# Output projection two cells after its transposes, and staging by DMA instead of GpSimd copies, in an attention kernel on one core

**Profile.** One profiled execution on the slowest core, in us unless ns is written; L12 is line 12 of the kernel. 1 busy time (PEld: TensorE's weight loads), 2 busy tenths in 40 slices (PEclk: granted clock), 3 DMA queues, 4 the chain that ended last, 5 costly groups with the idle time before them and its releaser, 6 DMA issues. The chain is left out here.

```text
span 4129.3 us, 64931 instructions
## 1 busy us (share of the span) xinstructions
PE 3151.2 (76%) x23502; PEld 1165.0 (28%) x23502; DVE 3288.4 (80%) x2998; ACT 3677.3 (89%) x2304; POOL 1381.6 (33%) x913
## 2 busy tenths in 40 slices
PE   6777777777777777777777777777777777777658
PEld 3432222222222222222222222222222222222124
DVE  4768888888888888888888888888888888888736
ACT  5569999999999999999999999999999999999955
POOL 2413333333333333333333333333333233333332
PEclk9889999999999999999999999999999999999979
DMA  2000000000000000000000000000000000000001
GB/s 58 1 1 1 1 0 0 0 0 0 0 0 0 0 0 0 0 0 0 0 0 0 0 0 0 0 0 0 0 0 0 0 0 0 0 0 0 1 1 41
DMA packets 17052, 10.68 MB, mean 3 GB/s; under 512 B 240, under 2 KB 16624, under 8 KB 17008
## 3 DMA queue, kind: packets, MB, share of 16 engines
q1 hardware_dynamic: 17008, 10.11, 0.9%
HBM read 5.91 MB, written 4.19 MB: 2 GB/s over the span
## 5 line engine op out<-in xcount | busy, mean ns | idle before, releaser
L838 ACT ACTIVATE ex<-st 128x2048 f32<-128x2048 f32 x1920 | 3474.6, 1896 | 263.3 <-PE att_psum L921 228.5
L921 PE MATMUL att_psum<-ex,v_now 128*32 128x512 f32 x16384 | 2013.7, 612 | 778.4 <-ACT ex L838 738.2
L921 PEld LDWEIGHTS att_psum<-ex,v_now 128*32 128x32 f32 x16384 | 444.8, 111 | 1991.0 <-issue 1202.9
L761 POOL TENSOR_TENSOR gain<-sums,iw 128x128 f32<-128x128 f32 x128 | 57.2, 447 | 2231.2 <-DVE sums L1056 2231.2
L771 POOL TENSOR_TENSOR turned<-turned 128x544 f32<-128x544 f32 (+1 forms) x256 | 756.4, 2955 | 20.1
L1051 DVE STREAM_TRANSPOSE turned<-att_psum 128x512 f32<-128x512 f32 x512 | 363.5, 710 | 212.8 <-POOL att L784 116.7
L974 DVE TENSOR_REDUCE peak<-att_psum 128x4 f32<-128x1024 f32 x256 | 307.9, 1203 | 217.7 <-PE att_psum L874 217.5
L986 DVE COPY st<-att_psum 128x1024 f32<-128x1024 f32 x256 | 308.0, 1203 | 169.8 <-PE att_psum L889 169.8
L1029 DVE SCALAR_TENSOR_TENSOR ex<-frac 128x2048 f32<-128x2048 f32 x128 | 382.4, 2988 | 7.3 <-PE att_psum L921 7.2
L1033 DVE SCALAR_TENSOR_TENSOR frac<-frac 128x2048 f32<-128x2048 f32 x128 | 385.0, 3008 | 0.1
L1037 DVE SCALAR_TENSOR_TENSOR bits<-frac,bits 128x2048 f32<-128x2048 f32 x128 | 325.9, 2546 | 1.1
(11 more groups left out here) (152 smaller groups left out, 1972.4 us busy)
## 6 DMA issues: line engine op xcount, KB each, us to landing
x<-in_x_dram SPq DMA_DIRECT2D x8, 512.0 KB, 7.5
out_dram<-x SPq DMA_DIRECT2D x4, 1024.0 KB, 5.1
groups<-in_groups_dram SPq DMA_DIRECT2D x1, 652.0 KB, 7.0
params<-in_params_dram SPq DMA_DIRECT2D x1, 632.0 KB, 6.6
early<-in_early_dram SPq DMA_DIRECT2D x1, 392.0 KB, 3.4
```

What stands on the lines that cost most here:

```text
L838: nc.scalar.activation(ex[:, 2 * jj + k].rearrange("p b k q -> p (b k q)"), st[:, h, jj].rearrange("p b q -> p (b q)"), ACT.Exp, scale=sca ...
L921: ins = nc.tensor.matmul(psum[STRIP * b:STRIP * (b + 1), PV + (c // HPP) % 4, :], v_now[:, b, kc, h * HPP + jj, :], ex[:, 2 * jj:odd + 1:o ...
```

**Starting point.**

| What | Value |
|---|---|
| median of 3 runs | 4132.83 us |
| profiled execution, its own time | 4131.24 us |
| its span | 4129.3 us |
| ScalarE busy | 3677.3 us (89%) |
| VectorE busy | 3288.4 us (80%) |
| TensorE matmul busy | 3151.2 us (76%) |
| GpSimd busy | 1381.6 us (33%) |
| mean granted TensorE clock | 0.968 |

**Reference program.**

```python
x = x + 0.5 * ffn(layernorm(x))
# attention of layernorm(x); 16 heads of 8 dimensions, 16 channels
Q, K, V = proj(Wq, bq), proj(Wk, bk), proj(Wv, bv)      # (B, H, S, D)
def wl_step(acc, wl):
    cpm, iw = wl                                        # cos(phase_modulators), one channel
    m = cpm[None, :, None, None]
    scores = einsum('bhqd,bhkd->bhqk', Q * m, K * m) * SCALE
    scores = scores * cos(KERR * scores * scores)
    out = einsum('bhqk,bhkd->bhqd', softmax(scores), V)
    return acc + out * iw, None
combined = scan(wl_step, 0, ...) / 16
x = x + einsum('bse,ef->bsf', combined, Wo) + bo
x = x + 0.5 * ffn(layernorm(x))
```

**Patch.** In the plan of cells, wo goes from cell 8 to cell 9, two cells after turn (cell 7), and a nat burst goes to cell 8 between them; the other nat bursts go from cells 10-13 and 17-20 to 11, 13-15 and 17-19, peak from 22 to 21, and the last st bursts from 24-27 to 23, 24, 25 and 27. With a burst between, turn is the burst before last when wo comes up, so wo needs no wait of its own but in the last body and behind it. The copies of `gp` and `rows` on GpSimd (and for the first body on VectorE) become DMA transfers from SBUF to SBUF, issued by SyncE.

```diff
--- before.py
+++ after.py
@@ -657,18 +657,19 @@
     plan = [[] for _ in range(CELLS)]
     for b in range(BPQ):
         plan[b].append(("st", (1, b)))
-    if not first:
-        plan[7].append(("turn", 0))
-        plan[8].append(("wo", 0))
     if not last:
         plan[4].append(("k", 0))
         plan[5].append(("q", 0))
         plan[6].append(("v", 0))
+    if not first:
+        plan[7].append(("turn", 0))
+        plan[9].append(("wo", 0))
+    if not last:
         for n in range(PAIRS * BPQ):
-            plan[(10, 11, 12, 13, 17, 18, 19, 20)[n]].append(("nat", (n // BPQ, n % BPQ)))
-        plan[22].append(("peak", 0))
+            plan[(8, 11, 13, 14, 15, 17, 18, 19)[n]].append(("nat", (n // BPQ, n % BPQ)))
+        plan[21].append(("peak", 0))
         for b in range(BPQ):
-            plan[24 + b].append(("st", (0, b)))
+            plan[(23, 24, 25, 27)[b]].append(("st", (0, b)))
     return plan
 
 
@@ -746,12 +747,6 @@
         @block.gpsimd
         def _(pool):
             with taken(pool):
-                def stage(i, used):
-
-                    pool.wait_ge(work_used, used)
-                    nc.gpsimd.tensor_copy(gp[:], s.groups[:, bass.ds((i % GROUPS) * GCOLS, GCOLS)]).then_inc(staged, 1)
-                    nc.gpsimd.tensor_copy(rows[:], s.ft[:, bass.ds((i // GROUPS) * QTOK, QTOK)]).then_inc(staged, 1)
-
                 def fold(i, half, first, last=False):
 
                     h = i * 4 + half
@@ -791,24 +786,33 @@
                 for j in range(HPG):
                     at = (j % HPP) * V1 + HD
                     nc.gpsimd.memset(v_next[:, :, :, j, at:at + 1], 1.0).then_inc(zeros_set, 1)
-                stage(1, PROLOGUE.index(("v", 0)) + 1)
 
                 def body(i, first, last):
                     if not first:
                         fold(i - 1, 3, False)
-                    if first:
-                        stage(2, bursts_before(0) + place("v", 0, True, False) + 1)
                     for half in range(3):
                         fold(i, half, first, last)
                 body(0, True, False)
-                with pool.Fori(1, BODIES - 2) as i:
-                    fold(i - 1, 3, False)
-                    stage(i + 2, bursts_before(i) + (place("v", 0, False, False) + 1))
-                    for half in range(3):
-                        fold(i, half, False)
-                body(BODIES - 2, False, False)
+                with pool.Fori(1, BODIES - 1) as i:
+                    body(i, False, False)
                 body(BODIES - 1, False, True)
                 fold(BODIES - 1, 3, False)
+
+        @block.sync
+        def _(sp):
+            with taken(sp):
+                def stage(i, used):
+
+                    if used is not None:
+                        sp.wait_ge(work_used, used)
+                    sp.dma_start(gp[:], s.groups[:, bass.ds((i % GROUPS) * GCOLS, GCOLS)]).then_inc(staged, 16)
+                    sp.dma_start(rows[:], s.ft[:, bass.ds((i // GROUPS) * QTOK, QTOK)]).then_inc(staged, 16)
+
+                stage(0, None)
+                stage(1, PROLOGUE.index(("v", 0)) + 1)
+                stage(2, bursts_before(0) + place("v", 0, True, False) + 1)
+                with sp.Fori(1, BODIES - 2) as i:
+                    stage(i + 2, bursts_before(i) + (place("v", 0, False, False) + 1))
 
         @block.scalar
         def _(act):
@@ -854,7 +858,7 @@
 
                     if kind in ("k", "q"):
                         if kind == "k":
-                            pe.wait_ge(staged, (i + 1) * 2 + 2)
+                            pe.wait_ge(staged, (i + 1) * 32 + 32)
                         w = gp[:, GK:GK + P] if kind == "k" else gp[:, GQ:GQ + P]
                         for t in range(2):
                             ins = nc.tensor.matmul(psum[:, slot + t, :], w, rows[:, t * BANK:(t + 1) * BANK],
@@ -895,7 +899,8 @@
                             ins = nc.tensor.transpose(psum[0:STRIP, slot + t // 4, (t % 4) * P:(t % 4 + 1) * P],
                                                       att[:, t, :], col(p, "ident"))
                     elif kind == "wo":
-                        pe.wait_ge(work_used, n)
+                        if last:
+                            pe.wait_ge(work_used, n)
                         pe.wait_ge(wo_staged, i)
                         for t in range(8):
                             ins = nc.tensor.matmul(psum[:, slot + t // 4, (t % 4) * P:(t % 4 + 1) * P],
@@ -937,14 +942,12 @@
                 body_loop(pe, body)
                 n0 = bursts_before(BODIES - 1) + 6
                 for u, kind in enumerate(("turn", "wo")):
-                    burst(kind, 0, n0 + u, 2 * (u % 2), BODIES, False, False)
+                    burst(kind, 0, n0 + u, 2 * (u % 2), BODIES, False, True)
 
         @block.vector
         def _(dve):
             with taken(dve):
 
-                nc.vector.tensor_copy(gp[:], s.groups[:, 0:GCOLS]).then_inc(staged, 1)
-                nc.vector.tensor_copy(rows[:], s.ft[:, 0:QTOK]).then_inc(staged, 1)
 
                 def evacuate(kind, k, n, slot, i, first, last):
 
@@ -956,6 +959,7 @@
                         return PROLOGUE.index((kind, k)) if zero(i + 1) else place(kind, k, first, last)
 
                     if kind == "k":
+                        dve.wait_ge(staged, (i + 1) * 32 + 32)
                         ins = nc.vector.tensor_scalar(km[:].rearrange("p b q -> p (b q)"),
                                                       banks.rearrange("p a q -> p (a q)"), gp[:, GKA:GKA + 1], None, ALU.add)
                     elif kind == "q":
@@ -1100,7 +1104,7 @@
                 stage_wo(BODIES)
                 n0 = bursts_before(BODIES - 1) + 6
                 for u, kind in enumerate(("turn", "wo")):
-                    evacuate(kind, 0, n0 + u, 2 * (u % 2), BODIES, False, False)
+                    evacuate(kind, 0, n0 + u, 2 * (u % 2), BODIES, False, True)
                 dve.wait_ge(work_used, n0 + 2)
 
 
```

**After the run.** The edit saved 2.7% of the run time.

The changed kernel takes 4021.03 us (median of 4 runs, 4018.87 to 4021.99) against 4133.21 us for the kernel before, run beside it (4131.75 to 4134.72): a ratio of 0.9728, 95% interval 0.9711 to 0.9745, 112 us less. The prediction's range of 3992 to 4045 us holds it; its point, 4008 us, was 13 us too low.

What follows compares the result with a forecast made beforehand. ScalarE was taken to bound the attention, waiting for TensorE's products with V. The sum was 4132.8 - 130 (long wait gone) + 3 to 10 (given back), about 4008 us, range 3992 to 4045.

Steps and rivals of the forecast that it cites:

- The main cause: Output projection in cell 8: TensorE idles 2.67 us for VectorE's copy of the transposes, giving ScalarE's long wait of 4.5 us.
- The size of the long wait: ScalarE's long waits for TensorE's products with V: about 139 us of 228.5 us, 4.5 us in the body shown.
- the four short waits: ScalarE, in cells where VectorE makes one exponential: about 0.7 us each, 128 in all, 90 us, left by the change.
- A wait of a few tenths is left: ScalarE behind the moved projection: a few tenths of a us remain, so 4.2 of 4.5 us go in 31 bodies, 130 us.
- 0 to 1 us a body: VectorE, with evacuations closer together and no pause for catching up, may give back this much of the gain.
- The copies taken from GpSimd stand on no path that ends last: GpSimd's copies, made DMA transfers: they end no path last; as transfers they may cost a few microseconds in the prologue.
- The prologue: Before the attention: the DMA transfers that replace the copies may cost a few microseconds here.
- The way to a slower kernel, VectorE falling behind,: VectorE, 80% busy, falls behind in shorter bodies, holding TensorE over 4.5 us a body; with 6 us, 4180 us; slower 0.03.

**Why the prediction was right on the cause and 13 us too low.**

A body is one of the 32 rounds of the attention, and has 32 cells; in a cell TensorE multiplies ScalarE's exponentials with V, and in the cells 8, 15, 24 and 31 VectorE makes one of the exponentials. Sums of waits are over bodies 1 to 31 of a profile, counted from 0 like the cells.

**The main cause.** In the kernel before, TensorE reached the output projection right behind the product of cell 7 and stood idle 2.67 us for VectorE's copy of the transposes. All later products queued behind it, and ScalarE, which may run only two cells ahead of them, waited 3.9 to 6.2 us in nearly every body, in the cell behind cell 9. Taking TensorE's wait away where it stood, with the projection in its old cell on other data, brought 132 us (4131.4 to 3998.9 us). Moving the projection by one cell and nothing else brought 94 us, the whole new plan without DMA 107 us, and the full change 112 us. This is shown. Part of the long wait is the clock's: with the copies by DMA in the old plan, TensorE idled 2.0 us at this place in all of the bodies 1 to 30; in the five bodies where its granted clock stayed at full behind that, ScalarE waited 1.6 us, and where it fell, 2.5 to 4.9 us.

**The size of the long wait** was predicted at 139 us in all, from ScalarE's 228.5 us of waits less four short ones of 0.7 us a body. Added up from the timeline it was 138 us before and nothing after. Of the four short waits, which the prediction left as they were, three stayed; the one at the start of cell 9 grew by 9 us in all.

**"A wait of a few tenths is left" where the projection now stands** was too cautious: behind cell 9 nothing is left, so 138 us were gained where the sum took 130.

**VectorE giving back "0 to 1 us a body", and 3 to 10 us in the sum**, is the term that was too small. 22 us of new waits came up at other cells, and 9 us at the start of cell 9: 31 us, or 1.0 us a body, the upper end of the stated 0 to 1, but the sum took less than a third of it. The 8 us gained beyond the sum's 130 offset part of this, so that the point is off by 13 us and not by more is in part luck. The 9 us come from the transfers (below). The other 22 have two sources.

One is VectorE, as the prediction named it. The product of cell 15 needs VectorE's exponential, and in bodies 1 to 30 it starts 0.05 to 0.06 us behind the end of it, before and after. Its rows before, where ScalarE began cell 16 at 2159.69:

```profile
2157.62 2.27 DVE L1041 SCALAR_TENSOR_TENSOR ex<-ex,bits 128x2048 f32<-128x2048 f32 x1
2159.95 1.92 PE L921 MATMUL att_psum<-ex,v_now 128*32 128x512 f32 x16 [0.73 <-DVE ex L1041]
```

And after, where ScalarE began cell 16 at 2099.01:

```profile
2098.56 2.27 DVE L1045 SCALAR_TENSOR_TENSOR ex<-ex,bits 128x2048 f32<-128x2048 f32 x1
2100.88 3.98 PE L926 MATMUL att_psum<-ex,v_now 128*32 128x512 f32 x32 [1.06 <-DVE ex L1045]
```

VectorE is done 0.2 us after ScalarE begins cell 16 before, and 1.8 us after it now, so the product ends too late for cell 17 and ScalarE waits 0.56 us at 2103.28. This stands in 15 bodies at 0.3 to 0.6 us, 7 us in all, with the granted clock at full. With the new plan and the copies left on GpSimd the waits in cell 17 are 29 us, and with the projection alone moved one cell later 35 us, in part longer through the clock. That the lost pause alone makes VectorE late shows with the wait taken away in the old cell: in most bodies the product of cell 15 started 2.0 us behind the end of ScalarE's exponential of that cell, where the kernel before had mostly 1.0 to 1.3, with the same plan; that was just short of making ScalarE wait.

The other source, for which the prediction had no term, is TensorE's granted clock, as far as the rows tell: the 12 us of waits in the cells 2 and 3 each stand behind a fall of it, and so does one wait of 2.52 us in cell 17. A windows view of the kernel after shows such a fall (columns: busy time and count for PE, PEld, DVE, ACT, POOL, then the granted clock):

```profile
core 0: us, PE busy (x) PEld busy (x) DVE busy (x) ACT busy (x) POOL busy (x), PEclk, DMA share, GB/s
2030.00:2045.00 15.00, 8.64 (x72) 2.40 (x72) 11.16 (x6) 14.23 (x9) 7.51 (x4) 1.00 0.00 0
2045.00:2053.00 8.00, 7.68 (x40) 2.22 (x40) 4.58 (x6) 7.29 (x5) 0.00 (x0) 0.58 0.00 0
```

TensorE's own rows of that stretch:

```profile
2035.26 1.92 PE L926 MATMUL att_psum<-ex,v_now 128*32 128x512 f32 x16 [1.60 <-ACT ex L842]
2038.94 3.73 PE L926 MATMUL att_psum<-ex,v_now 128*32 128x512 f32 x32 [1.75 <-ACT ex L842]
2042.60 1.13 PE L893 MATMUL att_psum<-qs,km 32*128 32x256 f32 x8
2045.32 2.76 PE L926 MATMUL att_psum<-ex,v_now 128*32 128x512 f32 x16 [1.59 <-ACT ex L842]
2048.01 2.08 PE L893 MATMUL att_psum<-qs,km 32*128 32x256 f32 x8
```

From 2035 to 2045 it was never idle for more than 1.75 us at a time, but often, in the cells without bursts; then a score burst that takes 1.13 us at 2042.60 takes 2.08 at 2048.01, and a product of 1.92 us takes more, and ScalarE waits 1.63 us at 2053.92. The kernel before had its fall behind the long idle stretch (same view and columns, of the kernel before):

```profile
2128.00:2133.00 5.00, 2.14 (x18) 0.42 (x16) 5.00 (x7) 4.35 (x4) 3.27 (x2) 1.00 0.00 0
2133.00:2138.40 5.40, 5.38 (x34) 2.65 (x37) 4.27 (x5) 1.54 (x1) 0.00 (x0) 0.68 0.00 0
```

So the change moved the falls rather than ending them: within the attention the clock fell 29 times before, each time around the projection, and 22 times after, mostly in cell 1; the mean granted clock went only from 0.968 to 0.972. With the wait removed in place it fell once, the mean was 0.982 and the extra waits were gone. That the falls make the waits in the cells 2 and 3 is read from the slower rows; no run changed the clock alone, and why it falls in one body and not in the next wasn't tried. The two levels are 2.4 and 1.2 GHz, at which one matmul of the projection takes 272 ns (the median) and up to 580 ns. The Trainium skill, "TensorE: Matmul & The Clock Gate", section "What's actually happening", says that the clock is cut to half when the engine has been idle, by how busy it has lately been; the 0.68 behind the 2.67 us idle stretch agrees.

**"The copies taken from GpSimd stand on no path that ends last"** was wrong for the old plan, and harmless for the new one. GpSimd's copies stood in front of the copy that TensorE waited for (timeline of the kernel before):

```profile
2128.19 2.28 DVE L1041 SCALAR_TENSOR_TENSOR ex<-ex,bits 128x2048 f32<-128x2048 f32 x1
...
2128.50 2.29 POOL L752 COPY gp<-groups 128x326 f32 x1 [4.74 <-DVE v_next L969]
...
2130.73 1.03 POOL L753 COPY rows<-ft 128x1024 f32 x1
...
2131.03 0.82 DVE L1059 COPY wo_now<-params 33x128 f32 x1
```

The copy of the projection's weights ends 0.09 us after GpSimd's copy of the rows ends. Over all bodies, before and then after:

```profile
L1059 DVE COPY wo_now<-params x32: 155/820/823, 390.0 to 3951.9; 33x128 f32 x30, 33x128 f32<-33x128 f32 x2
```

```profile
L1063 DVE COPY wo_now<-params x32: 156/176/178, 389.2 to 3844.9; 33x128 f32 x30, 33x128 f32<-33x128 f32 x2
```

The copy of the weights took 0.82 us and takes 0.18 us since, and the copy of the transposes stands right behind it. With DMA staging in the old plan the kernel gained 17 us. In the new plan that copy has a cell of time to spare, so the 0.6 us are worth nothing, and the transfers cost something in their turn: ScalarE's wait at the start of cell 9 becomes up to 1.25 us, not 0.65. Issued some cells later, they leave it at 0.65. The prediction looked for the price of the transfers in the prologue alone. Both parts together brought 114 us on the chip where they were run again, less than the 107 + 17 that they bring apart.

**The prologue** was named at "a few microseconds" for the transfers. The first exponential starts at 246.0 us and started at 245.0; with only the projection moved, which leaves the prologue as it was, it started at 242.4, so no cost clear of this spread is shown.

**The way to a slower kernel, VectorE falling behind,** began but didn't reach the end. VectorE's busy time rose from 3288.4 to 3334.5 us though two copies left it. Two groups of the page before show where, beside the two of after (3253 and 2795 ns):

```profile
L1033 DVE SCALAR_TENSOR_TENSOR frac<-frac 128x2048 f32<-128x2048 f32 x128 | 385.0, 3008 | 0.1
L1037 DVE SCALAR_TENSOR_TENSOR bits<-frac,bits 128x2048 f32<-128x2048 f32 x128 | 325.9, 2546 | 1.1
```

These passes run once in each of the four cells whose exponential VectorE shares. Beside no GpSimd instruction one took some 2.3 us; beside GpSimd's fold of the channels some took 2.34 and others 3.4 to 3.7 us, in the same cells in body after body. With the new plan the second pass of cell 15 and the first of cell 24 take 3.4 us where they took 2.34, though they ran beside the fold before as well; what decides it wasn't tried. These two groups grew by (416.4 - 385.0) + (357.8 - 325.9) = 63 us, with the new plan alone as well, and not with DMA staging alone (3008 ns for the first). VectorE's late exponential in cell 15, above, costs ScalarE some 7 us. How much of its lateness comes from these longer passes is open: with only the projection moved they stayed at 3008 ns, and the waits in cell 17 were there all the same.

**What to carry to other kernels.**

When an engine that runs in program order waits for the result of its own last burst, put one piece of independent work between the two: here one product of 1.9 us covered a copy of 1.2 us and took away a wait of mostly 4 to 4.5 us a body, since the projection and slower products had queued behind it. Read the price of a wait from the engine that sets the end (4.5 us), not from the one that waits (2.67 us), and allow for part of it coming back as small waits elsewhere (here 31 of 138 us): a pause that goes is also taken from the engines that used it to catch up, here VectorE. A helper's copy that "stands on no path" has to be looked at for what its neighbours pay: which engine's instruction grew while it ran.
